# The mean square of a layer-norm output: from eight squares with accumulated sums to variance times squared root

### What is the reference?

```python
def _layernorm(x, axis=-1, eps=1e-05):
    m = jnp.mean(x, axis=axis, keepdims=True)
    v = jnp.var(x, axis=axis, keepdims=True)
    return (x - m) / jnp.sqrt(v + eps)

def _rmsnorm(x, weight):
    var = jnp.mean(jnp.square(x), axis=-1, keepdims=True)
    return x * jax.lax.rsqrt(var + EPS) * weight
...
x = _rmsnorm(hidden_states, ln_weight)          # hidden_states = _layernorm(x)
h_q = (x @ w_q.T).reshape(b, lq, H, DH)
...
return hidden_states + out
```

### What was edited?

The output of the layer norm has a mean of zero and a mean square of variance times squared root. DVE works out this product in three operations on 128x4 numbers (`rms` on DVE: twice times `rs`, then plus epsilon), and ACT's eight squares with sums are gone. DVE's `rms(0)` moves into the loop, behind `ln_nmr` at block 5; `rms(1)` moves ahead of the first `ln_low`; on POOL `rms(1)` moves ahead of `residual(0)`.

```diff
@@ POOL
             ln_rstd(pool, 2, 0)
             rms(0)
             ln_rstd(pool, 2, 1)
+            rms(1)
             residual(0)
             low0(F0_Q, F0_Q1)
-            rms(1)
             residual(1)
@@ ACT
-            def squares(f):
-
-                act.wait_ge(ln_sems[2]["nmr"], f + 1)
-                for b in range(4 * f, 4 * f + 4):
-                    if b >= 1:
-                        act.wait_ge(ln2_ss, b)
-                    act.activation(rep1[:, :, :].rearrange("p b e -> p (b e)"), x[:, b, :], ACT.Square, bias=nmr[:, b:b + 1],
-                                   scale=rs[:, b:b + 1], accum_out=hs[:, b:b + 1]).then_inc(ln2_ss, 1)
-
...
-            squares(0)
             apply2(0)
             apply2(1)
...
             high0(F0_Q)
-            squares(1)
             v_evac0(5)
             apply2(4)
             apply2(5)
@@ DVE
+            def rms(f):
+
+                own = slice(4 * f, 4 * f + 4)
+                dve.wait_ge(ln_sems[2]["rstd"], f + 1)
+                dve.tensor_tensor(hs[:, own], mv[:, own, 1], rs[:, own], ALU.mult).then_inc(ln2_ss, 1)
+                dve.wait_ge(ln2_ss, 2 * f + 1)
+                dve.tensor_tensor(hs[:, own], hs[:, own], rs[:, own], ALU.mult).then_inc(ln2_ss, 1)
+                dve.wait_ge(ln2_ss, 2 * f + 2)
+                dve.tensor_scalar(ve2[:, own], hs[:, own], EPS, None, ALU.add).then_inc(ln2_eps, 1)
...
                 if b == 5:
                     ln_nmr(dve, 2, 0)
-
-
-            def rms(f):
-                dve.wait_ge(ln2_ss, 4 * f + 4)
-                dve.tensor_scalar(ve2[:, 4 * f:4 * f + 4], hs[:, 4 * f:4 * f + 4], 1.0 / D, EPS, ALU.mult, ALU.add).then_inc(ln2_eps, 1)
+                    rms(0)
...
-            rms(0)
             dve.wait_ge(lnw_loaded, 16)
             weighted(0)
             weighted(1)
             ln_nmr(dve, 2, 1)
+            rms(1)
             for b in range(4):
                 ln_low(dve, 2, b)
                 if b < 2:
                     weighted(b + 2)
-            rms(1)
             weighted(4)
             weighted(5)
```

### What did one profiled run look like?

The page is one execution under the profiler, slowest core; times in us unless marked ns, Lnnn a source line. Parts: engine busy times, 40 slices in busy tenths (PEclk is TensorE's granted clock), DMA queues, the critical chain, the costliest instruction groups (busy, mean ns, idle before and its releaser), DMA issues.

```text
span 1754.5 us, 26813 instructions
## 1 busy us (share of the span) xinstructions
PE 1717.5 (98%) x8736; PEld 1441.9 (82%) x8736; DVE 1024.5 (58%) x1940; ACT 757.4 (43%) x1996; POOL 549.4 (31%) x465
## 2 busy tenths in 40 slices
PE   8999999999999989999999999999999999979998
PEld 6878888888888877788888888888888888858887
DVE  7548777877877857553352534535253352577775
ACT  5544454544544553543442434444243542442221
POOL 4444544544545523422120212212122120122221
PEclk9999999999999999999999999999999999989999
DMA  5111101100110112111110111101011110123231
GB/s 173 49 35 39 40 22 36 42 27 27 42 36 18 49 44 66 29 52 50 40 52 20 57 37 51 51 27 51 25 51 49 39 51 20 28 78 107 97 108 48
DMA packets 51067, 85.92 MB, mean 49 GB/s; under 512 B 6208, under 2 KB 10560, under 8 KB 51008
## 3 DMA queue, kind: packets, MB, share of 16 engines
q1 hardware_dynamic: 50112, 84.96, 15.8%
q10 hardware_dynamic: 896, 0.21, 0.1%
HBM read 83.04 MB, written 2.10 MB: 49 GB/s over the span
## 4 chain that ended last, share of the span: by engine, by line
PE 90%; DVE 6%; issue 2%; ACT 1%; POOL 1%; DMA 0%; SPq 0%; DVEq 0%; ACTq 0%; POOLq 0%
PE bank L276 25%; PE bank L278 25%; PE bank L277 25%; PE bank L303 5%; PE bank L1484 3%; PE bank L1722 3%; PE bank L1665 3%; DVE w_o L266 1%; DVE sm L1134 0%; DVE q_t L1102 0%; DVE x L1112 0%; DMA raw<-l_k_dram 0%; DVE x L1398 0%; DVE v_st L1140 0%; DVE sc L1136 0%
## 5 line engine op out<-in xcount | busy, mean ns | idle before, releaser
L266 POOL TENSOR_TENSOR w_o<-raw,w_o 128x512 fp32r<-128x512 f32 x48 | 62.3, 1297 | 525.6 <-ACT w_o L261 525.6
L276 PE MATMUL bank<-w_o,o_t 128*128 128x512 f32 x512 | 207.7, 406 | 3.2 <-DVE o_t L1337 1.8
L278 PE MATMUL bank<-w_o,o_t 128*128 128x512 f32 x512 | 200.5, 392 | 0.0
L277 PE MATMUL bank<-w_o,o_t 128*128 128x512 f32 x512 | 199.7, 390 | 0.0
L953 ACT ACTIVATE p<-sm,nmx 128x128 f32<-128x128 f32 x256 | 99.8, 391 | 172.1 <-DVE nmx L1324 169.4
L1337 DVE TENSOR_TENSOR o_t<-bank,o_t 128x512 fp32r<-128x512 f32 x64 | 44.2, 691 | 201.2 <-ACT o_t L970 201.2
L1316 DVE TENSOR_TENSOR sm<-bank,b_sb 128x512 f32<-128x512 f32 x64 | 43.9, 685 | 161.9 <-PE bank L1665 161.9
L1358 DVE TENSOR_TENSOR x<-bank,x 128x512 f32<-128x512 f32 x128 | 88.4, 691 | 71.1 <-PE bank L278 69.7
L769 ACT ACTIVATE p_t<-bank 128x512 fp32r<-128x512 f32 x64 | 38.3, 599 | 203.4 <-PE bank L303 203.4
L629 POOL TENSOR_TENSOR q_sq<-q_raw 128x512 f32<-128x512 f32 x64 | 71.5, 1117 | 163.9 <-ACT q_raw L738 163.9
L276 PE MATMUL bank<-wide,xn_t 128*128 (+1 forms) x288 | 119.2, 414 | 0.0
(11 more groups left out here) (206 smaller groups left out, 4572.1 us busy)
## 6 DMA issues: line engine op xcount, KB each, us to landing
raw<-l_q_dram SPq DMA_DIRECT2D x64, 256.0 KB, 2.7
raw<-l_o_dram SPq DMA_DIRECT2D x64, 256.0 KB, 2.6
raw<-l_k_dram SPq DMA_DIRECT2D x40, 256.0 KB, 2.6
raw<-l_v_dram SPq DMA_DIRECT2D x40, 256.0 KB, 2.7
pk<-f_p_dram SPq DMA_DIRECT2D x33, 256.0 KB, 3.5
ps<-f_s_dram SPq DMA_DIRECT2D x33, 256.0 KB, 4.1
raw<-ctx_t_dram SPq DMA_DIRECT2D x12, 256.0 KB, 2.7
x<-x_in_dram SPq DMA_DIRECT2D x8, 256.0 KB, 4.3
```

Source lines behind the costliest of these rows:

```text
L266: eng.tensor_tensor(dst, raw[:, chunks.slot(i), :], dst_high.bitcast(F32), ALU.subtract).then_inc(w_low_p if chunks.pattern[i] == "P" else ...
L276: pe.matmul(dst, lh, rh, start=(first and k == 0), stop=False)
L277: pe.matmul(dst, lh, rl, start=False, stop=False)
L278: last = pe.matmul(dst, ll, rh, start=False, stop=(final and k == n - 1))
```

### What were the times without the change?

| | us |
|---|---|
| median of 3 runs | 1756.29 |
| lowest and highest run | 1754.96, 1756.82 |
| profiled execution: span | 1754.5 |
| PE busy in it | 1717.5 (98%) |
| DVE busy | 1024.5 (58%) |
| ACT busy | 757.4 (43%) |
| POOL busy | 549.4 (31%) |

### What was predicted before the run?

PE, busy 98% of the span, was taken as the bound, with gain only in its waits for weighted rows 4 and 5: 2.2 + 1.8 + 0.6 - 0.4 = 4.2 us, giving 1752.1 us, range 1750.6 to 1754.6.

### What happened to the run time?

About level: a run takes 0.16% less time than it did.

The changed kernel took 1753.34 us (median of 20 runs, 1751.89 to 1755.44) against 1756.33 us (median of 20 runs, 1753.49 to 1758.11) for the kernel before: 3.0 us less, ratio 0.9984 with a 95% interval of 0.9977 to 0.9990, or 1.8 to 4.0 us. The prediction was 1752.1 us. The profiled execution has a span of 1750.3 us, against 1754.5.

The account below looks back on a forecast made before the run.

Parts of the forecast that it names:

- the first half: First half of the blocks: PE has no wait to lose there, so no gain.
- the extra small operations: Three small DVE operations ahead of a `zt_lo` that has about 0.7 us of slack; no term in the sum.
- the earlier rows: Weighted rows 4 and 5: `weighted` starts at about 722.5 instead of 724.68, a gain of 2.2 us.
- the clock: Behind PE's waits for weighted rows 4 and 5: idle halves TensorE's granted clock to 0.50; without this gain about 1754 us.
- slow matmuls and transposes: Behind PE's waits: nine matmuls give back 9 x 0.20 = 1.8 us, the second transposes 0.6 us.
- a new wait for the last row: PE's short new wait for the last weighted block, costing about 0.4 us.
- if the clock stays full: Behind PE's waits for weighted rows 4 and 5: condition for giving back 1.8 us in matmuls and 0.6 in transposes.
- The other side: DVE's three operations use up slack, POOL's root delays `residual` and `xn`, clock still falls: about 1757.5 us; slower 0.04.

### Why was the prediction right in kind and too large?

- **Right: where the time lies.** The prediction placed the whole gain in TensorE's wait for the weighted rows 4 and 5, behind the second four squares on ScalarE. With only these squares put back in their old place (sums to a dead tile) the changed kernel took 1756.87 us against 1756.59 for the kernel before; with only the first four put back it kept its gain (1754.11 against 1756.59). That is the main cause: the second squares stood in ScalarE's program order ahead of the rows for which TensorE waits; put back there they leave nothing of the 3.0 us. Removing them was not needed: with all eight squares kept and the second four moved into ScalarE's earlier gaps, the old kernel took 1753.35 us.
- **Right: the first half and the extra small operations cost nothing.** The prediction gave them 0. With the first four squares back ahead of the first normalised blocks the kernel took 0.9982 of the time of the kernel before; without them it is 0.9984.
- **Slightly too large: the earlier rows.** The prediction said that `weighted`, VectorE's product of the normalised block with its weights, starts 2.2 us earlier, and that TensorE's first wait falls to 0.3 us. Measured from the transposes of weighted row 3 it started 2.1 us earlier but took 3.57 us for two blocks instead of 3.37, and the wait fell from 2.49 to 0.59 us, so by 1.9.
- **Right for one trace: the clock.** The prediction added 1.8 + 0.6 - 0.4 = 2.0 us for slow matmuls and transposes, less a new wait for the last row. The 0.6 set a 1.11 beside a 0.44 of transposes without a wait; behind their wait they took 0.66 us at the full clock, so it was about 0.45. Feeding TensorE nine matmuls in the idle time, with the rows as late as before, shortened the stage from the transposes of weighted row 3 to the first scores from 22.08 to 20.24 us (18.30 with the change) and the kernel from 1756.24 to 1754.62 us.
- **Wrong: the step "if the clock stays full", taken from one trace.** The prediction took the fall of the clock in the profiled execution as a fixed part of the kernel before. Behind nearly the same wait (2.48 us, second squares back with their sums in a dead tile) another execution kept the full clock. Of 42 executions of the kernel before 12 have a mean granted clock of 0.998 or more, too high for a fall as long as the one in the trace, with a median of 1755.4 us; 30 have 0.996 or less, with 1757.0. Where the clock didn't fall there was nothing to give back. The last layer norm took 0.2 to 0.7 us longer in the trace of the changed kernel. Together this is 3.6 us gained on an execution like the one trace and 1.2 on one like the other, an estimate of 2.9 us in the mean if all 30 fell, where the prediction had 4.2 for all. That each of the 30 fell in this stage is not shown. The end of the first attention, ahead of the change, took 19.64 us in two traces and 21.1 to 21.2 in six, also with the clock, and how often it does so in each kernel stays open; so the mechanism of the gain is shown, and its size of 3.0 us only in part.
- **The other side.** Slower was given 1757.5 us if the three small operations that VectorE gets in place of the squares used up the slack of its next eviction of a bank. They delayed that eviction's start by 0.5 us and TensorE still didn't wait.

### What carries over to other kernels?

An engine that is 43% busy can still hold the engine that is 98% busy: look for what stands ahead, in program order, of the operation that ends the wait, and move it into an earlier gap before rewriting it. Price a fall of the clock from several executions, not from one trace, and check what the following stage's own waits do. An experiment that adds a buffer must not move the other buffers: reuse a dead one, or the layout is tested as well.

### What did the runs show of the hardware?

- A wait of about 2.4 us of TensorE, with the same work ahead of it, was followed by 1.2 GHz in some executions and by 2.4 GHz in another: a granted clock of 0.50 (before, wait of 2.49 us) and 0.54 (second squares back with a new tile, 2.38 us), and one of 1.00 (second squares back with a dead tile, 2.48 us). The Trainium skill, "TensorE: Matmul & The Clock Gate", Part 1, says that the window by which the clock is set runs freely and doesn't restart with the kernel, so that the point of change varies; these traces fit that (22.08 and 21.54 us from the transposes of weighted row 3 to the first scores with the fall, 20.18 without), but no run here shows the window itself.
- The end of the first attention, the same in all kernels, took 19.64 us at a granted clock of 1.00 in two traces and 21.1 to 21.2 us in six, with a clock of 0.66 to 0.70 from 625 to 630 us.
- Moving tiles by 32 bytes a partition lengthened matmuls of `w_v` and `w_q` from 389 and 390 to 395 ns, and the kernel from 1756.87 to 1773.23 us (the second squares back, without and with the new tile; on two chips on which the kernel before took 1756.59 and 1756.24 us). Which operand's address matters wasn't tried.
- In the changed kernel `weighted` took 3.57 us for two blocks beside two of POOL's `residual`, and 1.41 us for two at 704.27 us, where POOL worked on 128x4 numbers. The Trainium skill, "SBUF — State Buffer", Terms, describes one pair of ports shared by VectorE and GpSimd and held exclusively by one instruction; the rows agree in kind, but no run here took the one away from the other.
